# One pool of eight PSUM banks, given out by a table, in a two-layer transformer kernel

## The chip, the cores and the metric

The kernel runs on one core of one Trainium2 chip. The metric is device time in microseconds (us) of one execution. TensorE (PE) does the matrix products and writes them to PSUM, an accumulator of eight banks, each 512 fp32 values wide on 128 partitions; PEld in a profile is its weight load. VectorE (DVE) and ScalarE (ACT) read PSUM and write SBUF; GpSimd (POOL) and the DMA queues, here issued by SyncE (SP), work between SBUF and HBM. Each engine runs its own list of instructions in order, and semaphores tie the lists together.

## The reference

The input is x of 8 batches, 512 tokens, 256 channels, in fp32. Four sublayers follow, each of the form

```
x = x + layernorm(sublayer(layernorm(x)))
```

1. Attention with 16 heads of 16 channels. Keys and values come from a 128-wide down projection; a 32-wide rotary score, shared by all heads, is added; causal softmax; output projection.
2. A dense layer 256 to 1024 to 256 with ternary weights, a low-rank addition and a squared ReLU.
3. A mixer: a short causal convolution, cosines and sines of 32 x 8 values at 8 angles each, weighted running sums over the tokens, a contraction with queries, a gate, an output projection.
4. A dense layer 256 to 1024 to 256 with ReLU and biases.

## The kernel before, in words

Everything is tiled to 128 partitions. A batch passes through four chains of items. Chain a is attention, chain d the dense products and norms of sublayers 2, 3 and 4, chain m the mixer's elementwise work, chain p the preparation of the weights at the start. Attention of batch b runs beside the first dense layer of batch b-1 and the second of batch b-2, roughly. `chains` lists the items of each chain; `PARTS` says on which engine an item has work; `MERGE` is a table written out by hand that interleaves the chains for each engine ("a5 d a2" means five items of a, one of d, two of a). `merged` turns it into the engine's order, and nothing at run time alters that order.

An attention batch has 40 score units (four groups of heads, ten units each). A unit n passes through these steps:

- S (L948, PE): scores into a bank; needs the stacked operands by DMA.
- the reduction (L1439, DVE): adds the base scores and the mask, writes SBUF, finds the row maximum, and so ends the reading of that bank.
- exp (L1203, ACT), in SBUF.
- T (L956, PE): transposes of the exps into another bank, three units behind S.
- the copy of T to SBUF (L1210 on ACT; in batch 0 the odd units by L1378 on DVE).
- PV (L974, PE): the product with the values, summed over a group in one bank, then copied to SBUF by ACT (L1215).
- OT (L983, PE): transposes of these sums back, read by DVE (L1452, L1453).

After the last unit come attnT, out (L883), ystats (ACT squares, L1146), sum (DVE, L1359), and the next batch's norm, xT (L856) and projections (L873). The dense chain fills banks by L865 (transposes), L873 and L883 (products), and empties them by ACT (L1130, L1225, L1250, L1286) or DVE (L1359, L1394, L1547). The mixer's gather (L1042) sums two halves into one bank, read by the gate (L1530).

PSUM is one tensor of eight banks. `plan_banks` gives each opening its bank. Attention turns in banks 0, 1, 2 (in batch 0 its S, T and OT turn in 0, 1, 2, 4, 5), chain d turns in 4, 5, 6, PV always has bank 3, the mixer's memory always bank 7. Each bank has two semaphores, filled and drained. `may_fill` makes PE wait until the previous use of the bank was drained; `is_filled` makes a reader wait for the fill. PV and the mixer have signals of their own (`pv_done`, `o_copied`, `gathered`).

The variance of each layernorm is made by ACT squares whose accumulated sum is wanted and whose elementwise output is not. `spread` writes that unread output over some buffer: x1 for the y-squares, xnd for most, x2 for the last. So these squares carry waits that protect the buffer: ystats waits for f_sum of the batch before, fystats and oystats for g_sum (POOL's last sum, L792) of earlier batches.

Of the kernel before, what the change touches and what calls it, by code (L numbers as in the profile page):

```python
# [13 lines left out]
P = 128  # L14
B, T, D = 8, 512, 256
# [150 lines left out]

MERGE = {
# [12 lines left out]
    "act":  # L180
# [16 lines left out]
    "dve":  # L197
# [13 lines left out]
    "pool":  # L211
# [28 lines left out]

def plan_banks():

    place, uses = {}, {}

    def use(b, name, bank):
        uses[bank] = uses.get(bank, 0) + 1
        place[b, name] = (bank, uses[bank])

    last = {"a": 2, "d": 6, "first": 2}

    def names(item, n):
        pairs = {"xT": "xT", "attnT": "aT", "out": "y", "oout": "oout"}
        if item in pairs:
            return [pairs[item] + "0", pairs[item] + "1"]
        if item in ("ckv", "qr", "kr", "total"):
            return [item]
        if item in ("q", "k", "v", "base", "S", "T", "OT", "fxT", "fc", "fproj", "zxT", "gxT", "gc", "gproj"):
            return [f"{item}{n}"]
        if item == "query":
            return [f"q_{n}"]  # L260
        return [f"z{n}" if n < RH else "zs"] if item == "z" else []
# [10 lines left out]
    for b in range(B):  # L272
        use(b, "mem0", 7), use(b, "mem1", 7)
# [1424 lines left out]
```

## Time and profile before

| | |
|---|---|
| median of 3 runs | 1405.61 us (1403.63 to 1407.16) |
| profiled execution, span from first to last instruction | 1405.9 us |
| PE, DVE, ACT, POOL busy | 1216.6, 1089.1, 1052.2, 333.9 us |
| mean granted TensorE clock over the span | 0.936 |
| DMA | 101.65 MB, mean 72 GB/s |

The profiled execution is one run of the same program under the hardware profiler; its span is the only time given for it. A busy PE is matmul time with modelled ends, so it is an upper figure. A wait is written as "waiting line <- releaser", with the total, the number of times and the longest; the releaser is the instruction whose semaphore came last. Names such as work, ps and xnd are tensors: work holds most of attention's and the mixer's buffers, ps is PSUM.

### The profile page before, as it was taken

What the parts mean: (1) busy time and instruction counts of PE and PEld (TensorE: products, weight loads), DVE (VectorE), ACT (ScalarE), POOL (GpSimd) and SP (SyncE); (2) the same over time, 40 slices, a digit from 0 to 9 for tenths busy, and PEclk for the clock granted to TensorE, in tenths of its full rate; (3) what the DMA queues carried; (4) which work ended last, traced back from release to release, by engine and by line L of the source; (5) the groups of instructions that cost most, each with busy time, mean ns of one, the idle gap of its engine ahead of it and who ended that gap; (6) DMA issues with size and microseconds to landing.
All of it is one profiled execution on the core that took longest, in us unless ns stands there. A gap on an engine that the chain in (4) does not pass through costs nothing.

```text
span 1405.9 us, 23146 instructions
## 1 busy us (share of the span) xinstructions
PE 1216.6 (87%) x8060; PEld 778.2 (55%) x8060; DVE 1089.1 (77%) x2259; ACT 1052.2 (75%) x2103; POOL 333.9 (24%) x317
## 2 busy tenths in 40 slices
PE   5889885999899988998799989999899988977347
PEld 2575653465556754675556755666566655534224
DVE  3683388788788979889788989898688988887830
ACT  4675788797959878797859888788949887458522
POOL 3944110520133102320124112310133110510101
PEclk9799996999999999999999999999999999998669
DMA  8504141514142123521333041523151140031100
GB/s 254 113 9 102 27 130 42 115 31 116 46 102 72 23 75 88 126 46 41 98 91 82 24 128 28 132 44 103 38 120 38 26 131 28 23 96 50 37 0 15
DMA packets 72084, 101.65 MB, mean 72 GB/s; under 512 B 10640, under 2 KB 44064, under 8 KB 71968
## 3 DMA queue, kind: packets, MB, share of 16 engines
q1 hardware_dynamic: 71968, 100.16, 27.3%
q8 instruction: 66, 1.08, 0.3%
q14 instruction: 50, 0.41, 0.1%
HBM read 74.44 MB, written 25.69 MB: 71 GB/s over the span
## 4 chain that ended last, share of the span: by engine, by line
PE 54%; DVE 16%; ACT 16%; issue 6%; POOL 5%; SPq 1%; DMA 1%; POOLq 0%; DVEq 0%; ACTq 0%
PE ps L873 19%; PE ps L883 15%; PE ps L956 5%; DVE work L1516 4%; ACT work L1203 4%; PE ps L1042 4%; DVE work L1439 3%; PE ps L974 3%; PE ps L948 3%; ACT work L1210 3%; DVE work L1507 2%; ACT xnd L1146 2%; DVE work L1525 2%; PE ps L865 1%; DVE work L1394 1%
## 5 line engine op out<-in xcount | busy, mean ns | idle before, releaser
L1516 DVE TENSOR_TENSOR_SCAN work<-work 128x512 f32<-128x512 f32 x256 | 313.1, 1255 | 39.5 <-ACT work L1270 37.8
L1203 ACT ACTIVATE work<-work 128x384 f32<-128x384 f32 (+3 forms) x512 | 264.4, 559 | 54.6 <-DVE work L1439 52.7
L1439 DVE CUSTOM_DVE_ANT_0 work<-ps,work 128x384 f32<-128x384 f32 (+3 forms) x512 | 228.0, 486 | 90.8 <-PE ps L948 87.0
L752 POOL TENSOR_TENSOR later_norms<-later_norms,singles 128x2 f32<-128x2 f32 x112 | 97.0, 867 | 768.9 <-ACT xnd L1146 465.4
L956 PE MATMUL ps<-ident,work 128*128 128x128 f32 x1280 | 203.4, 285 | 21.4 <-DVE work L1439 10.2
L956 PEld LDWEIGHTS ps<-ident,work 128*128 128x128 f32 x1280 | 151.8, 145 | 84.5 <-issue 35.3
L1210 ACT COPY work<-ps 128x512 f32<-128x512 f32 x300 | 169.9, 573 | 7.8 <-PE ps L956 7.3
L1525 DVE TENSOR_TENSOR work<-work 128x1024 f32<-128x1024 f32 x128 | 160.0, 1250 | 4.3
L948 PE MATMUL ps<-work 96*128 96x384 bf16 (+3 forms) x512 | 124.1, 310 | 38.7 <-ACT work L1210 32.1
L873 PE MATMUL ps<-led_xTd,wf 128*128 128x512 f32 x256 | 120.3, 621 | 3.9 <-issue 3.9
L873 PE MATMUL ps<-led_xTd,wfc 128*128 128x512 f32 x256 | 118.0, 596 | 0.0
L883 PE MATMUL ps<-wpr,hid 128*128 128x256 f32 x512 | 115.4, 385 | 2.5 <-POOL hid L772 2.5
L883 PE MATMUL ps<-wf,hid 128*128 128x256 f32 x512 | 114.8, 385 | 0.8 <-issue 0.8
L883 PEld LDWEIGHTS ps<-wf,hid 128*128 128x128 f32 x512 | 98.7, 194 | 15.9 <-issue 2.5
L883 PEld LDWEIGHTS ps<-wpr,hid 128*128 128x128 f32 x512 | 97.4, 193 | 17.2 <-POOL hid L772 3.6
L1507 DVE SCALAR_TENSOR_TENSOR work<-work,smalls 128x512 f32<-128x512 f32 x128 | 95.2, 785 | 6.4 <-ACT work L1261 4.8
L772 POOL TENSOR_TENSOR hid<-hid 128x512 f32<-128x512 f32 x64 | 79.8, 1259 | 84.6 <-ACT hid L1225 84.5
L1266 ACT ACTIVATE work<-work 128x1024 f32<-128x1024 f32 x64 | 67.1, 1055 | 40.3 <-DVE work L1507 40.1
L974 PE MATMUL ps<-work 128*32 128x128 f32 x2560 | 94.8, 288 | 0.0
L1042 PE MATMUL ps<-work,sel 128*32 128x512 f32 x512 | 67.2, 646 | 31.7 <-DVE work L1525 31.6
L948 PEld LDWEIGHTS ps<-work 96*128 96x128 bf16 x512 | 42.7, 99 | 93.2 <-ACT work L1210 43.1
L873 PEld LDWEIGHTS ps<-led_xTd,wf 128*128 128x128 f32 x256 | 49.4, 199 | 62.2 <-issue 62.1
(176 smaller groups left out, 1950.7 us busy)
## 6 DMA issues: line engine op xcount, KB each, us to landing
work<-values SPq DMA_DIRECT2D x64, 256.0 KB, 3.1
work<-ratios SPq DMA_DIRECT2D x64, 256.0 KB, 3.2
scratch<-work SPq DMA_DIRECT2D x32, 384.0 KB, 4.7
work<-scratch SPq DMA_DIRECT2D x64, 192.0 KB, 3.9
work<-scratch SPq DMA_DIRECT2D x64, 128.0 KB, 4.2
x_in<-x SPq DMA_DIRECT2D x8, 512.0 KB, 6.7
work<-scratch SPq DMA_DIRECT2D x64, 64.0 KB, 4.3
values<-work SPq DMA_DIRECT2D x16, 256.0 KB, 3.2
```

Source lines behind the costliest of these rows:

```text
L873: i = mm(dst, l, r, start=j == 0, stop=j == len(pairs) - 1)
L883: i = mm(ps[:, bank(b, name), t * D:(t + 1) * D], lhs[:, j, tt * P:(tt + 1) * P], rhs[:, j, :], start=j == 0, stop=j == n_k - 1)
L948: i = mm(out_of(b, name)[:, at:at + nk], stack[0:SROWS, hg % 2, 0, j, qt * P:(qt + 1) * P], stack[0:SROWS, hg % 2, 1, j, 0:nk], start=True ...
L956: i = tr(ps[:, bank(b, name), t * P:(t + 1) * P], sc[:, n % 4, t * P:(t + 1) * P], ident[:])
L974: i = mm(ps[32 * j:32 * j + 32, PV, qt * P:(qt + 1) * P], v_all[:, v0:v0 + 32], pt[:, (hg * UNITS + u) % 6, at + t * P:at + (t + 1) * P], ...
L1042: i = mm(ps[l * W:(l + 1) * W, bank(b, f"mem{quad}"), :], sel[:], ring[:, at, m, :], start=half == 0 and m == 0, stop=half == 1 and m == M ...
L1203: i = s_.activation(part_of, part_of, ACT.Exp, scale=-1.0, bias=nmax[:, row:row + 1])
L1210: s_.copy(pt[:, n % 6, 0:nk], out_of(b, name)[:, 0:nk]).then_inc(*drains(b, name))
L1439: i = v_.tensor_tensor_reduce(sc[:, n % 4, at:at + nk], out_of(b, name)[:, at:at + nk], base_of(qt), -SCORE_SCALE, BIG, ALU.add, ALU.min, ...
L1507: i = v_.scalar_tensor_tensor(ring[:, SIN_HALF[r], m, :], kvr[:, slot, :], turns[:, r, m:m + 1], whole[:, COS_HALF[r], m, :], ALU.mult, AL ...
L1516: v_.tensor_tensor_scan(ring[:, at, m, :], pwr[:, slot, :], ring[:, at, m, :], 0.0, ALU.mult, ALU.add).then_inc(*scanned.one)
L1525: v_.tensor_tensor(both, both, qc[:, half * MH:(half + 1) * MH], ALU.mult).then_inc(*mixed.one)
```

## The change

A string of 1160 digits, `BANKS`, names the bank of each opening in PE's order, over all chains. `plan_banks` walks PE's merged order and takes one digit for every opening, PV and the mixer's memory among them, which then are uses like the others. It counts uses and fills of a bank apart, because PV and the gather still announce their fills by pv_done and gathered. o_copied is gone; the copy of the sums is now a drain of PV's bank. Of the 1152 uses with a predecessor, 374 follow a use by another chain.

The unread squares go to halves of hid or xTa whose tokens PE has read already. The waits for f_sum (in ystats) and g_sum (in fystats, oystats) go; znorm and gnorm, which write xnd, get the g_sum waits, and the copies of xT get a wait for the y-squares of the batch before. `MERGE` is broken into lines of another length; its words are the same, so every engine's order is unchanged.

```diff
+BANKS = (
+    "0123450123450123450123450213402514035401345014530241530412341024310432154032140524015420142503412504"
...
+    "756402137564213705642137056213756042137560421375602143756021")
...
+def bank_names(item, n):
+    pairs = {"xT": "xT", "attnT": "aT", "out": "y", "oout": "oout"}
+    if item in pairs:
+        return [pairs[item] + "0", pairs[item] + "1"]
...
+    if item == "PV":
+        return [f"PV{n // len(SUMS)}"] if n % len(SUMS) == 0 else []
+    if item == "gather":
+        return [f"mem{n // 2}"] if n % 2 == 0 else []
+    return [f"z{n}" if n < RH else "zs"] if item == "z" else []
...
 def plan_banks():
-    last = {"a": 2, "d": 6, "first": 2}
...
-                last[chain] = (last[chain] + 1) % 3 if chain == "a" else 4 + (last[chain] - 3) % 3
-                use(b, name, last[chain])
-    for b in range(B):
-        use(b, "mem0", 7), use(b, "mem1", 7)
-    return place, uses
+    place, uses, fills, digits = {}, [0] * 8, [0] * 8, iter(BANKS)
+    for chain, b, item, n in merged("pe"):
+        for name in bank_names(item, n) if chain != "p" else []:
+            bank = int(next(digits))
+            uses[bank] += 1
+            fills[bank] += item not in ("PV", "gather")
+            place[b, name] = (bank, uses[bank], fills[bank])
+    return place, uses, fills
...
         def may_fill(pe, b, name):
-            i, n = place[b, name]
+            i, n, _ = place[b, name]
             need(pe, drained[i], 0, n - 1)
...
                     if k == 0:
-                        need(pe, o_copied, b, hg)
+                        may_fill(pe, b, f"PV{hg}")
...
-                    need(pe, o_copied, b, n + 1)
+                    is_drained(pe, b, f"PV{n}")
...
+            def done_with(tokens_first, h):
+                return lambda t: tokens_first[:, t % 2, h * T // 2:(h + 1) * T // 2]
...
                 if item == "ystats":
                     is_filled(act, b, f"y{n}")
-                    need(act, f_sum, b - 1, 2)
-                    spread(3, n, pair_of(b, "y"), x1, y_stats)
+                    spread(3, n, pair_of(b, "y"), done_with(xTa, n), y_stats)
...
                 if item == "fystats":
                     is_filled(act, b, f"fproj{n}")
-                    need(act, g_sum, b - 2, 2)
-                    spread(1, n, pair_of(b, "fproj"), xnd, f_stats)
+                    spread(1, n, pair_of(b, "fproj"), done_with(hid, n), f_stats)
...
                 if item == "xT":
+                    need(act, y_stats, b - 1, 2)
                     copy_T(b, "xT", xTa)
...
-                    s_.copy(osb, ps[:, PV, :]).then_inc(*o_copied.one)
+                    s_.copy(osb, out_of(b, name)).then_inc(*drains(b, name))
...
                 if item == "znorm":
+                    need(act, g_sum, b - 2, 2)
...
                 if item == "gnorm":
+                    need(act, g_sum, b - 1, 2)
```

zstats, oystats, gstats and gystats are turned to hid in the same way as fystats; fstats still writes xnd.

## Rows read from the trace of the kernel before

**Rows 1.** Page part 1: busy time of each engine, share of the span, instructions.

```profile
PE 1216.6 (87%) x8060; PEld 778.2 (55%) x8060; DVE 1089.1 (77%) x2259; ACT 1052.2 (75%) x2103; POOL 333.9 (24%) x317
```

**Rows 2.** Busy time by stretch: us, engines with instructions, clock, DMA share, GB/s.

```profile
200.00:250.00 50.00, 26.93 (x251) 19.50 (x250) 43.03 (x85) 45.45 (x81) 6.25 (x6) 0.76 0.13 43
250.00:1150.00 900.00, 841.75 (x5836) 540.39 (x5836) 766.13 (x1622) 737.55 (x1478) 196.94 (x188) 0.97 0.30 75
1150.00:1406.00 256.00, 177.32 (x656) 104.61 (x653) 169.69 (x186) 136.66 (x253) 43.01 (x40) 0.83 0.12 39
```

**Rows 3.** Page part 4: chain that ended last, shares by engine.

```profile
PE 54%; DVE 16%; ACT 16%; issue 6%; POOL 5%; SPq 1%; DMA 1%; POOLq 0%; DVEq 0%; ACTq 0%
```

**Rows 4.** PE's waits, whole span: line, releaser: total us, times, longest.

```profile
PE ps L865 <- ACT xnd L1137: 38.7, 13, 7.4
PE ps L948 <- ACT work L1210: 32.1, 35, 11.7
...
PE ps L956 <- DVE work L1439: 10.2, 17, 1.9
PE ps L956 <- ACT work L1210: 9.6, 16, 1.8
PE ps L983 <- ACT work L1210: 7.9, 9, 1.1
...
PE ps L956 <- ACT work L1203: 0.9, 3, 0.5
```

**Rows 5.** PE's waits from 250 to 1150 us, the four kinds on banks.

```profile
PE ps L948 <- ACT work L1210: 11.3, 20, 1.3
...
PE ps L956 <- DVE work L1439: 8.3, 16, 1.6
PE ps L956 <- ACT work L1210: 6.4, 12, 1.0
PE ps L983 <- ACT work L1210: 6.0, 7, 1.1
```

**Rows 6.** PE's waits from 200 to 250 us, the longest.

```profile
PE ps L948 <- ACT work L1210: 16.1, 6, 11.7
```

**Rows 7.** Timeline of PE: start, us, instruction; T33 of batch 0.

```profile
85.75 0.60 PE L956 MATMUL ps<-ident,work 128*128 128x128 f32 x4
```

**Rows 8.** Timeline of DVE: copy of T31 of batch 0.

```profile
84.80 0.68 DVE L1378 COPY work<-ps 128x512 f32<-128x512 f32 x1
```

**Rows 9.** Timeline of PE: S39 of batch 1 (brackets: idle time before).

```profile
231.71 0.61 PE L948 MATMUL ps<-work 96*128 96x256 bf16 x2 [11.67 <-ACT work L1210]
```

**Rows 10.** Timeline of ACT: copy of T32, next exps, copy of T34, batch 1.

```profile
212.09 0.59 ACT L1210 COPY work<-ps 128x512 f32<-128x512 f32 x1
...
230.28 0.91 ACT L1203 ACTIVATE work<-work 128x384 f32<-128x384 f32 x2
231.09 0.56 ACT L1210 COPY work<-ps 128x512 f32<-128x512 f32 x1
```

**Rows 11.** Timeline of PE: first and last of seven bank waits, and OT0.

```profile
164.45 0.39 PE L948 MATMUL ps<-work 96*128 96x512 bf16 x1 [0.75 <-ACT work L1210]
...
174.13 0.66 PE L983 MATMUL ps<-ident,work 128*128 128x128 f32 x4 [0.93 <-ACT work L1210]
...
175.41 0.66 PE L956 MATMUL ps<-ident,work 128*128 128x128 f32 x4 [0.40 <-ACT work L1210]
```

**Rows 12.** Timeline of ACT: copy of the sums for OT0, copy of T13.

```profile
172.19 0.61 ACT L1215 COPY work<-ps 128x512 f32<-128x512 f32 x1
...
174.75 0.60 ACT L1210 COPY work<-ps 128x512 f32<-128x512 f32 x1
```

**Rows 13.** Waits of DVE and ACT, whole span: total us, times, longest.

```profile
DVE work L1439 <- PE ps L948: 87.0, 72, 11.7
...
DVE x L1359 <- POOL later_norms L752: 27.5, 15, 7.1
...
ACT xnd L1146 <- DVE x L1359: 8.6, 11, 2.0
```

More of the change, by code:

```diff
@@ L164 @@
 }
+BANKS = (
+    "0123450123450123450123450213402514035401345014530241530412341024310432154032140524015420142503412504"
+    "1534015234023167540236174052631740526317402536714235071436570461375403652703451627314265134271654301"
+    "5762340157306543176054132675043172504367250364725063472560341725603417263450716235740637516345716435"
+    "2146753216725147251476215472163742651347025314720534172506314275620137562401375621374056213740526374"
+    "0256740357263025364210375412370452130756243175604213506415326451627431276431746137416037514026537102"
+    "4571246537012463516703245610732456107324510372415037245735471304651326073561023765120746315027630412"
+    "6034716034761540671345613051605610546017640531740615406123574120673541206735412067354106735401673541"
+    "3725064173526014372064132706431250467125403275602375062370512750167560753607325602745621403765210436"
+    "2513046257130462571304257130245713257032415703614065273416025103765210736201354602354610243612064312"
+    "4063150236410534015234107253104726513042675314067534120675341675203416752043175624017562410751465024"
+    "1365720146750216457206347510635416234516234561320465132056124061240651420651436024513760251376450213"
+    "756402137564213705642137056213756042137560421375602143756021")
 MERGE = {
     "pe":
[11 rows of a table removed]
-    "act":
[16 rows of a table removed]
-    "dve":
[13 rows of a table removed]
[10 rows of a table added]
+    "act":
[15 rows of a table added]
+    "dve":
[12 rows of a table added]
     "pool":
[2 rows of a table removed]
+        "a p a4 p8 a3 d2 a4 d15 a3 d2 a4 d16 a7 d18 a3 d4 a2 d a2 d17 a d4 a2 d2 a4 d16 a d4 a2 d2 a4 d20 a7 d22 a2 "
+        "d34",
     "sp":
[3 rows of a table removed]
+        "d a14 d2 m3 d m5 d2 m9 a7 d m4 d2 m3 d m6 a3 m a2 m3 d3 a2 d2 m d m6 d m6 a m a4 m3 d3 a2 d m4 d2 m4 d m6 a3 "
+        "m a2 m2 d3 a2 d m4 d2 m4 d m7 a3 m a d a m d2 a2 d m4 d2 m4 d m5 a3 m a2 m2 d3 m a2 d m4 d2 m4 d m9 d5 m d "
+        "m4 d m12 d4",
 }
@@ L238, in turn_on_act @@
     return b in (0, B - 1)
-def plan_banks():
[L243 to L247, printed above, removed]
-    last = {"a": 2, "d": 6, "first": 2}
[L251 to L261, printed above, removed]
-    for chain in "ad":
-        for b, item, n in chains()[chain]:
-            for name in names(item, n):
-                if chain == "a" and b == 0 and item in ("S", "T", "OT"):
-                    last["first"] = (last["first"] + 1) % 5
-                    use(b, name, (0, 1, 2, 4, 5)[last["first"]])
-                    continue
-                last[chain] = (last[chain] + 1) % 3 if chain == "a" else 4 + (last[chain] - 3) % 3
-                use(b, name, last[chain])
-    for b in range(B):
-        use(b, "mem0", 7), use(b, "mem1", 7)
-    return place, uses
@@ new lines, in bank_names @@
+def bank_names(item, n):
+    pairs = {"xT": "xT", "attnT": "aT", "out": "y", "oout": "oout"}
+    if item in pairs:
+        return [pairs[item] + "0", pairs[item] + "1"]
+    if item in ("ckv", "qr", "kr", "total"):
+        return [item]
+    if item in ("q", "k", "v", "base", "S", "T", "OT", "fxT", "fc", "fproj", "zxT", "gxT", "gc", "gproj"):
+        return [f"{item}{n}"]
+    if item == "query":
+        return [f"q_{n}"]
+    if item == "PV":
[3 more added lines that the diff above has]
+    return [f"z{n}" if n < RH else "zs"] if item == "z" else []
@@ L277 @@
+def plan_banks():
+    place, uses, fills, digits = {}, [0] * 8, [0] * 8, iter(BANKS)
[5 more added lines that the diff above has]
+            place[b, name] = (bank, uses[bank], fills[bank])
+    assert next(digits, None) is None
+    return place, uses, fills
 class Signal:
@@ L304, in sandwich_kernel @@
                     c_ident, c_rope, c_mask, c_dist, c_sel, c_carry, out, scratch, values, ratios, rates):
-    place, bank_uses = plan_banks()
+    place, bank_uses, bank_fills = plan_banks()
     with ExitStack() as ctx:
@@ L440, in sandwich_kernel @@
         ps = ctx.enter_context(nc.psum_tensor("ps", [P, 8, 512], F32))
-        PV = 3
-        filled = {k: signal(f"bank{k}_filled", 0, 1, n) for k, n in bank_uses.items() if k != 7}
-        drained = {k: signal(f"bank{k}_drained", 0, 1, n) for k, n in bank_uses.items()}
+        filled = [signal(f"bank{k}_filled", 0, 1, n) for k, n in enumerate(bank_fills)]
+        drained = [signal(f"bank{k}_drained", 0, 1, n) for k, n in enumerate(bank_uses)]
         x_loaded = signal("x_loaded", 1, 16)
@@ L562, in is_filled @@
         def is_filled(eng, b, name):
-            i, n = place[b, name]
+            i, _, n = place[b, name]
             need(eng, filled[i], 0, n)
         def is_drained(eng, b, name):
-            i, n = place[b, name]
+            i, n, _ = place[b, name]
             need(eng, drained[i], 0, n)
@@ L973, in do @@
                                 u, at = place_of[j]
-                                i = mm(ps[32 * j:32 * j + 32, PV, qt * P:(qt + 1) * P], v_all[:, v0:v0 + 32],
+                                i = mm(ps[32 * j:32 * j + 32, bank(b, f"PV{hg}"), qt * P:(qt + 1) * P], v_all[:, v0:v0 + 32],
                                        pt[:, (hg * UNITS + u) % 6, at + t * P:at + (t + 1) * P],
@@ L1141, in pair_of @@
                 return lambda t: ps[:, bank(b, f"{tag}{t // 2}"), t % 2 * D:(t % 2 + 1) * D]
+            def done_with(tokens_first, h):
+                return lambda t: tokens_first[:, t % 2, h * T // 2:(h + 1) * T // 2]
             def spread(chain, h, src, unused, stats):
                 for t in tokens_of(h):
-                    i = s_.activation(unused[:, t, :], src(t), ACT.Square, scale=1.0 / D ** 0.5, bias=shift,
+                    i = s_.activation(unused(t), src(t), ACT.Square, scale=1.0 / D ** 0.5, bias=shift,
                                       accum_out=spreads[chain][:, t:t + 1])
@@ L1158, in do @@
                         is_filled(act, *((b - 2, "gxT1") if b > 1 else (0, "zxT1")))
-                    spread(1, n, lambda t: x1[:, t, :], xnd, f_stats)
+                    spread(1, n, lambda t: x1[:, t, :], lambda t: xnd[:, t, :], f_stats)
                 if item == "fystats":
                     is_filled(act, b, f"fproj{n}")
-                    need(act, g_sum, b - 2, 2)
-                    spread(1, n, pair_of(b, "fproj"), xnd, f_stats)
+                    spread(1, n, pair_of(b, "fproj"), done_with(hid, n), f_stats)
                 if item == "zstats":
                     need(act, f_sum, b, n + 1)
-                    spread(1, n, lambda t: x2[:, b % 2, t, :], xnd, f_stats)
+                    spread(1, n, lambda t: x2[:, b % 2, t, :], done_with(hid, n), f_stats)
                 if item == "oystats":
                     is_filled(act, b, f"oout{n}")
-                    need(act, g_sum, b - 1, 2)
-                    spread(2, n, pair_of(b, "oout"), xnd, o_stats)
+                    spread(2, n, pair_of(b, "oout"), done_with(hid, n), o_stats)
                 if item == "gstats":
                     need(act, o_sum, b, n + 1)
-                    spread(2, n, lambda t: x3[:, t, :], xnd, o_stats)
+                    spread(2, n, lambda t: x3[:, t, :], done_with(hid, n), o_stats)
                 if item == "gystats":
                     is_drained(act, b, f"gproj{n}")
-                    spread(2, n, lambda t: xnd[:, t, :], x2[:, b % 2], o_stats)
+                    spread(2, n, lambda t: xnd[:, t, :], done_with(hid, n), o_stats)
                 if item == "centre":
@@ L1212, in do @@
                     need(act, pv_done, b, n + 1)
+                    name = f"PV{n // len(SUMS)}"
                     if n >= len(SUMS):
                         is_filled(act, b, f"OT{n // len(SUMS) - 1}")
-                    s_.copy(osb, ps[:, PV, :]).then_inc(*o_copied.one)
+                    s_.copy(osb, out_of(b, name)).then_inc(*drains(b, name))
                 if item == "attnT":
```

1 line of the change is left out of this document (removed), and 82 rows, old and new, of the table MERGE.

## The prediction

> **What bounds the kernel now.** I read the page's first part, then busy time by stretch, then PE's waits. PE is busy 87% of the span, DVE 77%, ACT 75% [rows 1]. From 250 to 1150 us, where all chains run side by side, PE has 841.8 of 900 us, DVE 766.1 and ACT 737.6 [rows 2]: PE is nearest to full, but DVE and ACT are no more than 75 to 105 us behind it, and each engine takes its work in a fixed order. The chain that ended last is PE for 54% and DVE and ACT for 16% each [rows 3], so the bound changes hands: dense products hold PE, then a burst of softmax work holds ACT or DVE.
>
> Then PE's waits by line [rows 4]. A score step (S, L948) needs its stacked operands, by DMA, and a bank; where ACT's copy of a transposed tile (L1210) releases it, it waited for the bank. A transpose (T, L956) needs ACT's exp (L1203) and a bank; released by L1210 or by DVE's reduction (L1439), it waited for the bank. OT (L983) needs the copy of the sums (L1215); released by L1210, again the bank. These four rows, 32.1 + 10.2 + 9.6 + 7.9 = **59.8 us**, are PE's idle time for want of a bank. 11.3 + 8.3 + 6.4 + 6.0 = 32.0 of it fall into 250 to 1150 us [rows 5], 16.1 into 200 to 250 us alone [rows 6], where ACT has 45.5 and DVE 43.0 of 50 us and PE 26.9 [rows 2]. PE's wait for the norms before the dense transposes (38.7, L865) [rows 4] is no bank's and stays.
>
> **The change, part by part.** *The table.* Attention turned in three banks, the dense chain in three, PV and the mixer had one each. Now every opening takes the bank that the table names: 1160 uses, 1152 with a predecessor. Counted in openings in PE's order, a bank came back after 4 (median) and now after 7, for S and T alone likewise 4 and 7. Instructions, their sizes and every engine's order stay, so nothing is added to PE, DVE or ACT but waits of another content.
>
> Can a new handover hold PE up? I laid the table's 1152 handovers over this trace's semaphore times. None has its reader finish after the fill that now needs it began; half have 4 us or more to spare. The closest is T33 of the first batch: it starts at 85.75 us [rows 7], and DVE's copy of T31 ends at 84.80 + 0.68 = 85.48 [rows 8]. So the old schedule already obeys the new waits; with unchanged durations no step can be later than before. I price the new waits at 0; the bounds are 0 and the slower rival's price below.
>
> *What the 59.8 us give back.* For each bank wait the table names a predecessor that had been read earlier. The longest shows it: S39 of batch 1 starts at 231.71 after 11.67 us [rows 9] behind T34's copy, which ended at 231.09 + 0.56 = 231.65 [rows 10]; now it follows T32, whose copy ended at 212.09 + 0.59 = 212.68 [rows 10]. But the next transposes need exps that begin only at 230.28 [rows 10], because ACT is in a run of mixer work. PE would do one S 11 us early and stand there again. Of the 16.1 us I take **2**; the ends are 0 and 4.5, ACT's own idle time in those 50 us [rows 2].
>
> The other 59.8 - 16.1 = 43.7 us come as short waits in bursts. The burst of batch 1 has seven, from 0.75 us at 164.45 to 0.40 at 175.41, 3.69 us together [rows 11]. Without them PE runs ahead until it meets a result. Here that is OT at 174.13 [rows 11]: it needs the copy of the sums, done at 172.19 + 0.61 = 172.80 [rows 12]. So PE can be 1.33 us early there, and with the 0.40 us behind OT it leaves the burst 1.73 us early: 47% of 3.69. What is late next is ACT: its copy of T13 ended only at 174.75 + 0.60 = 175.35 [rows 12], and the exps and copies stand in one row on it. I take this share for all: 0.47 x 43.7 = **20.5 us**. The ends are 0 (ACT or DVE holds every burst) and 43.7 (PE holds all of it).
>
> *The clock.* From 250 to 1150 us the granted clock averages 0.97 [rows 2]; at two levels, 1.2 and 2.4 GHz, that is 0.06 x 900 = 54 us at the lower one. If all of it came from bank waits and were PE's time, 27 us would be the end above; 0 is the end below. Many of those stretches lie at norms or batch changes, so I take **3**.
>
> *DVE* waited 87.0 us for S [rows 13]. That gets shorter, but counts only through the bursts above, and is not added again.
>
> *The squares.* ACT's squares write over places already read (halves of hid and xTa) in place of x1, x2 or xnd. Shape and count stay. The removed waits were on sums of batches past; ACT's squares are held by DVE's sums 11 times for 8.6 us, all of them squares into xnd whose input is that very sum [rows 13], and no row has a square waiting for POOL's last sum (L792). Gain 0. The waits on that sum move to znorm and gnorm, later in the same order: 0. New is that the copies of xT wait for ACT's own squares, seven times; each ends within one of ACT's operations, bounded by its 0.61 us copy [rows 12], so at most 4.3 us. xT also waits for PE's transposes, which hide it: 0. Without that cover it would be the 4.3.
>
> **Sum.** 2 + 20.5 + 3 = 25.5 us. The profiled execution has a span of 1405.9, 0.3 above the median of the runs shown (1405.61), so I use it as it stands: 1405.9 - 25.5 = **1380 us**. A measurement of this kernel tells about 0.3% (4.2 us) from no change.
>
> **The rivals.**
> *All waits go* (chance 0.17). If PE is the real bound in the bursts, 43.7 + 4.5 + 3 = 51.2 us return: about 1355. For it speaks that PE is the busiest engine [rows 1]; against it that the waits end with ACT copies in an unbroken row on ACT. The Trainium skill, "Perfetto Trace Analysis", section "Identifying Performance Opportunities", says that a gap which keeps repeating on the engine that ought to be full can mean too few PSUM buffers; by that rule the result would be this one. The trace has the gaps, but also the busy reader behind them.
>
> *The wait only moves* (0.26). PE goes ahead by one or two fills, then waits for the exp of the next T or for the copy before OT, and the lead is lost at the batch's end, where out and the next batch need attention's last copy. Then only a few tenths a burst remain: taking one burst for each of the 32 groups of ten S steps, and 0.2 us each, 6 us: about 1399. One in three of these cases is no change that can be told. For it speaks the 11.67 us wait [rows 9, 10]; against it that dense products, not exps, often stand next on PE. The Trainium skill, "PSUM — Partial Sum Buffer", section "Engine vs sequencer instructions", says that ScalarE's and VectorE's queues are strict first in, first out, and that matmuls start in program order; by that rule a free bank helps the next instruction alone. The trace agrees: S39 waits at the head of PE's order while nothing behind it starts.
>
> *A dense reader holds attention* (0.05, slower). 374 of the handovers now cross chains. Banks of y, fproj and oout are read last by DVE's sums (L1359), which wait for POOL's powers: 15 times, 27.5 us [rows 13]. If such a bank were the next one an S needs, PE would wait out that time too, and nothing would be won: 1405.9 + 27.5 = 1433. It decides once a sum comes later than the fill that inherits its bank, which no handover of the old timing shows.
>
> *The forecast* has the remaining 0.52, from about 1368 to 1390: the share of 43.7 runs from a quarter to three quarters, 11 to 33 us, with the 5 of the other two terms.
>
> **Numbers.** Forecast, all-go and two thirds of only-moves are faster: 0.52 + 0.17 + 0.17 = 0.86. A third of only-moves is the same: 0.09. Slower: 0.05. The range takes in forecast, all-go down to 1354 and most of only-moves, up to 1402.
>
> **What would show it.** Right: the four bank rows fall from 59.8 to under 15 us; T's waits for exp (L956 after L1203, now 0.9 us [rows 4]) and OT's after L1215 grow to some 10 to 25; DVE's 87.0 us wait for S shrinks; PE's busy time stays within some 15 us of 1216.6. In 200 to 250 us PE still idles some 20 us, now before a T. All-go: those result waits stay small. Only-moves: they grow by about what the bank rows lose. Slower: S or T released by L1359 or L1394. I am wrong in kind if a bank row stays above 30 us.

## The result, and the profile after

The changed kernel takes **1393.92 us** (median of 4 runs, 1391.91 to 1395.58); the kernel before, run beside it, 1404.92. The ratio is 0.992 with a 95% interval of 0.9905 to 0.9935: about 11 us faster, within the range that was given and with the sign that was forecast, but less than half of the 25.5 us that the sum came to. That it lies in the range is owed to the rivals: the forecast by itself ended at 1390, and the range went on to 1402 for the sake of *the wait only moves*.

The bank waits did what was forecast. TensorE's waits over the whole span of the kernel after (waiting line, releaser, total, times, longest; S is now L953, T L961, PV L979, OT L988, the exp L1210, ACT's copy of T L1217, the copy of the sums L1223, the norms L1142):

```profile
PE ps L870 <- ACT xnd L1142: 48.7, 20, 7.0
...
PE ps L961 <- ACT work L1210: 22.8, 17, 15.1
PE ps L979 <- ACT work L1217: 12.0, 17, 1.9
...
PE ps L878 <- ACT xTa L1130: 10.5, 4, 4.6
PE ps L988 <- ACT work L1223: 7.3, 8, 2.0
...
PE ps L888 <- POOL hid L777: 6.2, 6, 2.4
...
PE ps L961 <- ACT work L1217: 0.6, 2, 0.4
PE ps L953 <- ACT work L1217: 0.5, 1, 0.5
```

The last two rows are all that is left of waits for a bank: 1.1 us of 59.8 [rows 4]. (One more row puts the mixer's small product, L1028, 1.5 us behind a copy of T; but T's copies are not the readers of its bank there, and the copy that it needs, L1135, ends at 503.94 + 0.59 = 504.53 us, right before it starts at 504.62.) Above them stands what took their place. T waits 22.8 us for exps (0.9 before), OT 7.3 for the copy of the sums (1.5), and PV 12.0 for the copies of T, a row that did not exist before. The dense transposes wait 48.7 us for norms (38.7). The page of the kernel after, its busy times and its chain:

```profile
PE 1196.9 (86%) x8060; PEld 774.7 (56%) x8060; DVE 1086.3 (78%) x2259; ACT 1050.2 (75%) x2103; POOL 338.9 (24%) x317
...
PE 47%; DVE 20%; ACT 16%; issue 8%; POOL 6%; DMA 2%; SPq 2%; POOLq 0%; DVEq 0%; ACTq 0%
```

Take TensorE's busy time from the span: 1405.9 - 1216.6 = 189.3 us idle before [rows 1], 1391.7 - 1196.9 = 194.8 after. **The idle time did not fall at all**; 58.7 us of bank waits went, about as much came back as waits for results, and the 14.2 us by which this profiled span is shorter stand in the busy time, which fell by 19.7. Busy time is more than work: a group of four transposes is drawn 0.60 us long, but where nothing stops TensorE the next row starts 0.43 us after it (160.94 to 161.37 us); where TensorE stops behind it, all 0.60 count. Fewer stops make less of that. A smaller part is the clock, whose mean over the span rose from 0.936 to 0.940: at two levels that is some 180 us at the lower one before, 2 x (1 - 0.936) x 1405.9, and some 167 after, and a row at the lower level is drawn longer.

Busy time by stretch (window, its length, PE, PEld, DVE, ACT, POOL, granted clock, DMA share, GB/s), against [rows 2]:

```profile
200.00:250.00 50.00, 24.49 (x249) 17.58 (x247) 43.19 (x83) 44.68 (x80) 6.85 (x6) 0.83 0.13 43
250.00:1150.00 900.00, 832.07 (x5852) 542.97 (x5853) 772.72 (x1637) 745.30 (x1499) 203.68 (x191) 0.97 0.30 77
```

and the waits of TensorE in the first of them, and DVE's for S over the span:

```profile
PE ps L961 <- ACT work L1210: 16.2, 5, 15.1
```

```profile
DVE work L1449 <- PE ps L953: 79.8, 50, 12.4
```

In 200 to 250 us nothing was won: 16.1 us for banks [rows 6] became 16.2 us for exps. S39 now runs early and T37 stands for 15.1 us behind ACT's mixer work.

Where the lead goes is seen by following one step. The first row of out (wo) in batches 2 and 7, in the kernel before:

```profile
384.87 3.62 PE L883 MATMUL ps<-wo,xTa 128*128 128x256 f32 x16
...
1158.09 4.97 PE L883 MATMUL ps<-wo,xTa 128*128 128x256 f32 x16
```

and in the kernel after:

```profile
385.20 3.62 PE L888 MATMUL ps<-wo,xTa 128*128 128x256 f32 x16
...
1148.38 5.53 PE L888 MATMUL ps<-wo,xTa 128*128 128x256 f32 x16
```

At the end of batch 2 nothing is left of what three batches of attention had gained; by batch 7 the lead is 9.7 us.

The worked example of the prediction shows how. Batch 1's burst begins 2.8 us earlier than before. TensorE's rows in it (start, length, operation, and in brackets the wait ahead of the row):

```profile
163.30 1.09 PE L979 MATMUL ps<-work 128*32 128x128 f32 x32 [1.02 <-ACT work L1217]
...
166.47 0.65 PE L979 MATMUL ps<-work 128*32 128x128 f32 x16 [0.65 <-ACT work L1217]
...
170.12 0.63 PE L988 MATMUL ps<-ident,work 128*128 128x128 f32 x4 [0.95 <-ACT work L1223]
...
173.12 1.13 PE L1028 MATMUL ps<-led_xTd,wzs 128*32 128x132 f32 x16 [1.49 <-issue]
174.19 1.12 PE L961 MATMUL ps<-ident,work 128*128 128x128 f32 x4
175.23 1.94 PE L979 MATMUL ps<-work 128*32 128x128 f32 x32
```

The bank waits of [rows 11] are gone, and four others stand there: twice PV for T's copies, OT for the sums, and the mixer's small product. The profile names no releaser for the last; the copy that it needs is the second of these rows of ACT:

```profile
171.94 0.60 ACT L1217 COPY work<-ps 128x512 f32<-128x512 f32 x1
172.40 0.62 ACT L1135 COPY led_xTd<-ps 128x512 f32<-128x512 f32 x1
```

The first is T13's copy, which ends at 172.54, and ended at 175.35 before [rows 12]: 2.8 us earlier, the lead that the burst came with, and no more. Then 32 matmuls of PV take 1.94 us where the same shape took 1.09 us at 163.30. The windows on both sides of 172.5 us say why:

```profile
160.00:172.50 12.50, 8.94 (x105) 6.72 (x102) 7.45 (x33) 12.30 (x29) 0.70 (x1) 1.00 0.31 64
172.50:179.30 6.80, 6.18 (x60) 4.42 (x61) 2.70 (x13) 4.19 (x11) 0.00 (x0) 0.50 0.09 24
```

The granted clock fell from 1.00 (2.4 GHz) to 0.50 (1.2 GHz) behind the four waits. In the kernel before, the same burst, shifted by its 2.8 us, ran at 1.00 throughout; its window, and from it the mixer's small product and the S behind the slow stretch:

```profile
162.80:182.80 20.00, 16.32 (x176) 10.86 (x175) 12.13 (x48) 18.73 (x43) 0.69 (x1) 1.00 0.34 73
```

```profile
176.22 0.68 PE L1023 MATMUL ps<-led_xTd,wzs 128*32 128x132 f32 x16
...
180.82 0.38 PE L948 MATMUL ps<-work 96*128 96x512 bf16 x1
```

and that S in the kernel after:

```profile
180.55 0.38 PE L953 MATMUL ps<-work 96*128 96x512 bf16 x1
```

The product was 176.22 - 173.12 = 3.1 us early, the S behind the slow stretch only 0.3. So both take leads here: the next result in the fixed order took what the missing bank waits had given, and the slow stretch took the lead with which the burst had begun. The experiments ask how much of this holds over all batches.

### The profile page after: what moved, and what is told of

Same layout as the page of the kernel before. It is cut to its first block, busy times and chain, and to the rows that moved or that the text cites. A ratio compares the mean times of both kernels' runs of the same rounds, so it can differ in the third digit from the quotient of the medians.

```text
span 1391.7 us, 23141 instructions
## 1 busy us (share of the span) xinstructions
PE 1196.9 (86%) x8060; PEld 774.7 (56%) x8060; DVE 1086.3 (78%) x2259; ACT 1050.2 (75%) x2103; POOL 338.9 (24%) x317
## 4 chain that ended last, share of the span: by engine, by line
PE 47%; DVE 20%; ACT 16%; issue 8%; POOL 6%; DMA 2%; SPq 2%; POOLq 0%; DVEq 0%; ACTq 0%
PE ps L878 19%; PE ps L888 10%; DVE work L1526 7%; DVE work L1449 4%; PE ps L961 4%; PE ps L1047 3%; ACT work L1210 3%; PE ps L979 3%; ACT work L1217 2%; PE ps L953 2%; DVE work L1517 2%; ACT hid L1155 2%; DVE work L1535 2%; DVE work L1404 1%; DVE work L1507 1%
## 5 line engine op out<-in xcount | busy, mean ns | idle before, releaser
L1210 ACT ACTIVATE work<-work 128x384 f32<-128x384 f32 (+3 forms) x512 | 265.0, 560 | 49.8 <-DVE work L1449 48.5
L757 POOL TENSOR_TENSOR later_norms<-later_norms,singles 128x2 f32<-128x2 f32 x112 | 100.6, 900 | 756.6 <-ACT hid L1155 553.4
L961 PE MATMUL ps<-ident,work 128*128 128x128 f32 x1280 | 199.5, 281 | 23.8 <-ACT work L1210 22.8
L961 PEld LDWEIGHTS ps<-ident,work 128*128 128x128 f32 x1280 | 151.2, 144 | 81.6 <-issue 63.0
L1217 ACT COPY work<-ps 128x512 f32<-128x512 f32 x300 | 170.6, 576 | 7.0 <-PE ps L961 6.5
L953 PE MATMUL ps<-work 96*128 96x384 bf16 (+3 forms) x512 | 123.0, 307 | 6.9 <-DMA work<-scratch 6.3
L979 PE MATMUL ps<-work 128*32 128x128 f32 x2560 | 95.1, 288 | 12.1 <-ACT work L1217 12.0
L979 PEld LDWEIGHTS ps<-work 128*32 128x32 f32 x2560 | 69.6, 114 | 30.2 <-issue 27.1
```

What stands on the lines that cost most here:

```text
L953: i = mm(out_of(b, name)[:, at:at + nk], stack[0:SROWS, hg % 2, 0, j, qt * P:(qt + 1) * P], stack[0:SROWS, hg % 2, 1, j, 0:nk], start=True ...
L961: i = tr(ps[:, bank(b, name), t * P:(t + 1) * P], sc[:, n % 4, t * P:(t + 1) * P], ident[:])
L979: i = mm(ps[32 * j:32 * j + 32, bank(b, f"PV{hg}"), qt * P:(qt + 1) * P], v_all[:, v0:v0 + 32], pt[:, (hg * UNITS + u) % 6, at + t * P:at ...
L1210: i = s_.activation(part_of, part_of, ACT.Exp, scale=-1.0, bias=nmax[:, row:row + 1])
L1217: s_.copy(pt[:, n % 6, 0:nk], out_of(b, name)[:, 0:nk]).then_inc(*drains(b, name))
```

## The experiments

Times are medians; the kernel before was run beside each kernel (1404 to 1406 us). The expectations name theories by letters. O: ACT's row, in its order, paces the bursts, and a wait for a bank is the shadow of that row. B: the bank waits have a worth of their own, whoever else is busy. P: TensorE paces. Later, when these had been sorted, C: the clock takes the lead back; F: the next result in the fixed order does.

**1. Which part of the change.** The table alone, with the squares and their waits as before:

```diff
-                    spread(3, n, pair_of(b, "y"), done_with(xTa, n), y_stats)
+                    need(act, f_sum, b - 1, 2)
+                    spread(3, n, pair_of(b, "y"), lambda t: x1[:, t, :], y_stats)
...
-                    need(act, g_sum, b - 1, 2)
```

> The table of banks alone: the unread squares go back to x1, xnd and x2, with their waits. Theory O (order): the whole 11 us of the change come from the banks; PE had idle time for want of a bank, and the squares' waits never held ACT. Expected 1393.9 us, within 3 us. Rival S (squares): the waits on f_sum and g_sum that were removed hold ACT as soon as PE runs ahead, so the squares are needed for the gain: 1398 to 1404 us.

Measured: 1393.0 us, ratio 0.9904 (0.9885 to 0.9923). The squares alone, with the banks as before (the same edit the other way round):

> The squares alone, with the banks of before. Theory O: no row of before has a square waiting for what was removed, so 1404.9 us, within 3 us. Rival S: 1398 to 1401 us.

Measured: 1405.67 us, ratio 0.9997 (0.9985 to 1.0009). The whole gain is the table's, and the squares are worth nothing, as priced.

**2. ACT's load in batch 1.** Half of batch 1's copies of T go to DVE, as batch 0's do, on the table and on the old banks:

```diff
-    return b > 0 or m % 2 == 0
+    return b > 1 or m % 2 == 0
```

> The changed kernel, and in batch 1 the 20 odd copies of T move from ACT to DVE as they stand in batch 0 already. Theory O: in the softmax bursts ACT's unbroken row of exps, copies and norms sets the pace, and the bank waits were only its shadow. 20 copies of 0.58 us, 11.6 us, come off ACT where DVE has room (10.2 of 20 us busy from 160 to 180 us): the changed kernel gains 4 to 9 us more, 1385 to 1390 us, and batch 1's units come earlier from unit 10 on. Rival B (banks were the bound, and their worth was lost to the clock): ACT's copies matter only through the bank, which is free now: within 2 us of 1393.9.

> The kernel before, with the same 20 copies on DVE. Theory O: the relief of ACT works without the new banks too, 3 to 8 us, 1397 to 1402 us; much of the bank waits of batch 1 (about 24 us from 100 to 250 us) goes without any bank being added, save the 11.7 us one. Rival B: the banks hold PE as before, within 2 us of 1404.9.

Measured: 1391.41 us (0.9891, 0.9868 to 0.9914) on the table and 1405.94 (1.0, 0.9983 to 1.0017) on the old banks. Theory O missed both. B's window holds on the old banks; on the table the median lies 0.5 us outside it, and the interval takes in both this window and no change. On the old banks the waits changed rows, L948's fell from 32.1 to 26.5 us and the one for DVE rose from 10.2 to 13.8 [rows 4], and the time stayed:

```profile
PE ps L948 <- ACT work L1210: 26.5, 27, 11.3
PE ps L956 <- DVE work L1439: 13.8, 25, 1.9
```

On the table TensorE did gain 4.2 us on the kernel after inside batch 1's burst, from 1.6 us behind it at 157 us to 2.6 ahead at 180; at 330 us it was 2.0 behind again. The window 285 to 330 us of that kernel, and after it that of the kernel after:

```profile
285.00:330.00 45.00, 40.02 (x322) 29.75 (x320) 35.99 (x87) 37.31 (x81) 6.87 (x6) 0.92 0.13 28
```

```profile
285.00:330.00 45.00, 40.02 (x336) 29.70 (x335) 39.24 (x94) 39.40 (x83) 6.88 (x6) 1.00 0.17 36
```

TensorE is busy for the same 40.02 us in both, but at 0.92 of the clock it got through 322 instructions instead of 336. That pointed to the clock. It isn't the copies' doing, though: the table alone of experiment 1 has the same slow stretches there:

```profile
285.00:330.00 45.00, 40.02 (x320) 29.78 (x319) 36.02 (x87) 37.37 (x81) 6.87 (x6) 0.92 0.13 29
```

**3. Which engine paces.** Each engine in turn was made lighter. ACT: the exps of all tiles but the shortest are made over the last half of their columns, so that half of most softmax numerators is left out; on the table, and on the old banks.

```diff
-                        part_of = sc[:, n % 4, at:at + (qt + 1) * P]
+                        part_of = sc[:, n % 4, at + (qt + 1) * P // 2 * (qt > 0):at + (qt + 1) * P]
```

> The changed kernel with less exp work: in rows of two to four blocks exp covers only the last half of the columns, the first half stays raw (left out: that half of the softmax numerators). That takes about 60 us off ACT (384 score columns fewer in each set of three such rows, at the slope between the 0.40 us row of 128 and the 0.72 us row of 512 columns), spread over all softmax bursts. Theory O (ACT's order paces the bursts): 20 to 35 us fall off, 1359 to 1374 us. Theory P (PE paces: its own order and its rows are what is left): under 8 us, 1386 to 1394.

> The kernel before with the same lighter exp (the first half of those rows left out). Theory O: the bank waits were the shadow of a busy ACT, so they fall from 59.8 to under 30 us without a bank being added, and the time falls by 20 to 35 us; what the pool is worth then (this kernel against the changed one with the same exp) shrinks below 8 us. Theory B (the three banks are a bound of their own): the bank waits stay above 40 us, and the pool is worth 11 us or more.

Measured: 1380.11 us (0.982, 0.9789 to 0.985) and 1391.7 (0.9901, 0.9879 to 0.9922). ACT lost 54 us of work and the time fell by 13.8 and 14.0, between the windows of O and P. The table is worth 11.6 us with the lighter ACT and 11 with the full one: the two add up. On the old banks the bank waits shrank far less than O had said:

```profile
PE ps L948 <- ACT work L1210: 23.6, 28, 12.0
...
PE ps L956 <- DVE work L1439: 11.9, 22, 1.6
PE ps L956 <- ACT work L1210: 7.4, 14, 1.5
```

With OT's 5.6 that is 48.5 us of 59.8. They are not a mere shadow of ACT's load; theory B's numbers hold.

DVE: one half of every other scan of the mixer left out (64 us of DVE's time).

```diff
+                    cols = slice(0, T // 2 if m == 0 else T)
-                    v_.tensor_tensor_scan(ring[:, at, m, :], pwr[:, slot, :], ring[:, at, m, :], 0.0,
+                    v_.tensor_tensor_scan(ring[:, at, m, cols], pwr[:, slot, cols], ring[:, at, m, cols], 0.0,
```

> The changed kernel with half of every other running sum left out (columns 0 to 255 of 512 where m is 0), some 75 us off DVE (128 times about 0.6 us). Theory O and theory P both: DVE is second in the bursts and first only in the mixer's tail: 10 to 20 us, most of it behind 1150 us. Theory D (DVE's order paces what is left): 30 us or more, and PE's waits for exps fall too.

Measured: 1380.32 us (0.9826, 0.9805 to 0.9847), 13.6 off, and most of it before 1150 us, not in the last stretch as expected.

TensorE in the bursts: 1536 of the 2560 matmuls of PV left out (only the last block of each sum is made), at 1.09 / 32 us each some 52 us.

```diff
-                        for t in range(qt + 1):
+                        for t in (qt,):
```

> The changed kernel with 1536 of the 2560 small PV matmuls left out (only the last block of each row of blocks is summed), about 54 us off PE, all in the softmax bursts. Theory O: PE waits longer instead, under 12 us fall off, 1382 to 1394. Theory P: 30 us or more, 1364 or less.

Measured: 1387.46 us (0.9871, 0.9849 to 0.9893): 6.5 off, in O's window.

TensorE in the dense stretches: half of the contraction of each fc product left out, 128 rows of 512 columns, some 58 us if each takes twice what a 256-column row of wo takes (3.62 / 16 us).

```diff
-                            [(wfc[:, c, n * P:(n + 1) * P], xd_c[c]) for c in range(DC)])
+                            [(wfc[:, c, n * P:(n + 1) * P], xd_c[c]) for c in range(1)])
```

> The kernel after with one of the two matmuls of each fc product left out (half of that contraction, 64 products), about 59 us of TensorE's rows where it works through dense products. Theory F (all three engines share the bound and the order hands it round, so 54 to 64 us off any one of them gave 14 us): 1376 to 1384 us. Theory P (TensorE paces the dense stretches, as its busy share of 92% from 250 to 1150 us suggests): 30 us or more off, under 1364 us. If the low clock follows a less busy TensorE, as with the lightened bursts, under 8 us: above 1386.

Measured: 1388.19 us (0.9871, 0.9842 to 0.99): 5.7 off, too little for theory F's number and far too little for P's; the window for a low clock that follows a less busy TensorE, above 1386, holds. Its stretch 250 to 1150 us and two of its waits:

```profile
250.00:1150.00 900.00, 804.71 (x5768) 531.34 (x5767) 775.76 (x1636) 744.51 (x1501) 202.26 (x190) 0.96 0.30 76
```

```profile
PE ps L888 <- POOL hid L777: 18.2, 6, 9.0
PE ps L953 <- DMA work<-scratch: 17.6, 4, 5.3
```

TensorE comes early and waits, for POOL 12 us more than in the kernel after and for the operands' DMA 11 us more; its busy time fell by 39 us and its idle time rose to 1389.3 - 1158.1 = 231 us. The mean clock fell from 0.94 to 0.926 here, and to 0.924 with the lighter bursts. So **the busiest engine is the one whose work is the cheapest**: 54 us off ACT or 64 off DVE give 14 us, 52 or 58 off TensorE give 6. What the order takes of that and what the clock takes isn't separated: 0.94 to 0.924 is 2 x 0.016 x 1388 = 44 us more at the lower level, and no run here holds the clock with a lighter TensorE.

Both ACT and DVE lightened, with the two edits above (the expectation says every eighth scan; it is every other one):

> The kernel after with ACT and DVE lightened together (the exps of all but the first kind of tile over half their columns, and every eighth scan over half of its tokens; what is left out is half of most softmax numerators and a part of the scans). Alone they gave 13.8 and 13.6 us. Theory F, the bound is shared and handed round in a fixed order: the gains add up, 24 to 32 us off the kernel after, 1362 to 1370 us. If each engine hid the other (both had to be faster for a burst to end earlier): 40 us or more off, under 1354. If both gains were the same stretch: under 18 us, above 1376.

Measured: 1369.18 us (0.9751, 0.9734 to 0.9769), 24.7 off, against 13.8 + 13.6 = 27.4: the gains add up within the noise, as F had it. The bound is handed from engine to engine; neither ACT nor DVE alone is the pace.

**4. The clock.** Extra matmuls of the identity with constant weights stand in TensorE's waits of 1.4 us and more. They go into the bank that the waiting step has been given already and are overwritten by it. WARM is a table of 32 steps with a number of matmuls for each; first with 512 columns.

```diff
             def do(b, item, n):
+                if (b, item, n) in WARM:
+                    name, times = WARM[b, item, n]
+                    may_fill(pe, b, name)
+                    for _ in range(times):
+                        mm(out_of(b, name), ident[:], wfc[:, 0, 0:T], start=True, stop=True)
```

> The kernel after, with 230 extra matmuls (identity by 512 columns of wfc) put at 32 places where its trace shows TensorE waiting 1.4 us or more; each set goes into the bank that the waiting step has been given and is overwritten by it, so no result changes. They take some 108 us of TensorE's time inside 121.5 us of its waits. Theory C (the lead that the table gives is taken back by TensorE's low clock after its few, longer waits): the granted clock stays at 1.00 behind the filled waits, the low-clock time after 60 us falls from 149 to under 60 us, the lead of 2.8 us with which batch 1's first burst begins is kept to its end, and the time falls by 10 to 25 us: 1369 to 1384 us. Theory F (the lead is lost because TensorE, early or fast, meets the next result in its fixed order): the low-clock time falls as well, but the waits grow by as much and the progress at 1150 us is within 4 us of the kernel after; what is won comes from the last 200 us alone, where little lies beside TensorE: 1384 to 1392 us. If the extra matmuls overrun their waits the time rises above 1394.

> The kernel before with the same kind of extra matmuls, 164 at 23 of its own waits of 1.4 us or more that are for results, not for banks (no extra work fits into a wait for a bank). Theory C: the low clock is what took back the pool's gain, so the kernel before wins much less from this than the kernel after: under half of what the kernel after wins. Theory F: both win about the same, from the last 200 us: 1396 to 1404 us.

Measured: 1433.33 us (1.0199, 1.0173 to 1.0224) and, on the old banks, 1438.07 (1.0237, 1.0213 to 1.0262). The edit was mis-sized. The source line of the first (operation, count, shortest, median and longest in ns, first and last start in us, then the shape with the number of rows sampled for it):

```profile
L934 PE MATMUL ps<-wfc,ident x460: 591/592/889, 171.1 to 1393.3; 128*128 128x512 f32 x154
```

230 matmuls are 460 rows: one in fp32 is two rows in the trace, and the sets overran their waits. The clock nevertheless rose from 0.94 to 0.985. So the same tables once more with 256 columns, half the time each:

```diff
-                        mm(out_of(b, name), ident[:], wfc[:, 0, 0:T], start=True, stop=True)
+                        mm(out_of(b, name)[:, 0:D], ident[:], wfc[:, 0, 0:D], start=True, stop=True)
```

> The kernel after with the same 230 extra matmuls at the same 32 waits, now 256 columns wide instead of 512: in the first try each took two passes of 0.43 us, so these take some 0.43 us each, 100 us in all, inside waits of 121.5 us. Theory C (the low clock takes the lead back): the 2.8 us that batch 1's first burst brings along are kept, as they were in the first try (3.1 us ahead at S20), nothing overruns at T37, and the low-clock time after 60 us falls from 149 to under 60 us; the time falls by 10 to 25 us, 1369 to 1384 us. Theory F (the next result in the fixed order takes it back): the lead is lost by batch 2 all the same, progress at 1150 us within 4 us of the kernel after, and only the last 200 us win: 1384 to 1392 us. Above 1394: some sets still overrun.

Measured: **1377.56 us**, ratio 0.9802 (0.9787 to 0.9817): 16.4 us below the kernel after. Theory C's window holds and F's does not. On the old banks:

> The kernel before with its 164 extra matmuls at 23 waits for results, 256 columns wide instead of 512, some 71 us in waits of 86 us. Theory C: it wins under half of what the kernel after wins by the same (under 8 us). Theory F: both win the same, from the last 200 us: 1396 to 1403 us.

Measured: 1393.94 us (0.9927, 0.9911 to 0.9943): 11 us, more than C's 8 and too much for F's window as well. There the longest wait, S39's for a bank, had been left empty; the next kernel fills it too, through the bank of the first gather:

```diff
+    (1, 'S', 39): ('mem0', 22),
```

> The kernel before with its filled waits and, new, 22 extra matmuls ahead of S39 of batch 1, written into the bank of the first gather, which is free there: they fill the 10.2 us that S39 waits for a bank. The low-clock stretches at 220 to 237 us should go. Theory C (with the clock held on both sides the table is worth 16 us, of which the clock takes 5 back): 1391 to 1395 us, as without this set. If the difference of 16.4 was mostly that stretch at the low clock: 1388 us or less.

Measured: 1392.98 us (0.9926, 0.9912 to 0.9939), no further gain, as C had it here. Its waits for banks are still there, in many short pieces:

```profile
PE ps L980 <- ACT work L1242: 20.2, 34, 1.4
...
PE ps L988 <- ACT work L1242: 10.3, 16, 1.8
...
PE ps L1015 <- ACT work L1242: 8.0, 9, 1.1
...
PE ps L988 <- DVE work L1471: 7.3, 17, 1.1
```

And those of the table with filled waits, for results:

```profile
PE ps L904 <- ACT xnd L1181: 16.7, 22, 2.1
...
PE ps L1018 <- ACT work L1256: 12.0, 17, 1.9
PE ps L1000 <- ACT work L1249: 10.2, 18, 1.3
```

The first row of out in batch 7, on the old banks with filled waits and then on the table with filled waits:

```profile
1156.62 3.69 PE L909 MATMUL ps<-wo,xTa 128*128 128x256 f32 x16 [0.35 <-issue]
```

```profile
1137.36 3.69 PE L922 MATMUL ps<-wo,xTa 128*128 128x256 f32 x16 [0.34 <-issue]
```

With filled waits the table's lead there is 19.3 us; without, it was 9.7. Filling the waits moved this step by 1.5 us on the old banks and by 11.0 on the table (from one trace each; with the squares alone, which are worth nothing, it starts at 1154.77 us, 3.3 earlier than in the kernel before); behind it, where little lies beside TensorE, the rest of the program took 235.1 us on the old banks (247.8 with empty waits) and 237.9 on the table (243.3). In batch 1, on the table, the clock behind 172.5 us is now 1.00 and PV takes 1.09 us again; the S that stood at 180.82 and 180.55 us starts at 178.00, so the 2.8 us that the burst brings along are kept. The window, then that S:

```profile
172.50:179.30 6.80, 6.18 (x71) 3.96 (x70) 3.85 (x16) 6.03 (x15) 0.00 (x0) 1.00 0.37 71
```

```profile
178.00 0.38 PE L992 MATMUL ps<-work 96*128 96x512 bf16 x1
```

By the ratios, the table with both sides filled is worth 0.9802 / 0.9926 = 0.9875, or 17.5 us (give or take some 3); as it stands, 11. So about 6 us of the table's worth appear only with the waits filled, give or take some 3 to 4, as far as two sets of extra matmuls, each laid out for its own kernel's waits, can be compared.

That is not because the table's kernel stands at the lower clock for longer. Added up from the clock's records in the four traces, the time at the lower level up to this row of batch 7 is 99.8 us on the old banks and 95.3 on the table, and 51.2 and 44.3 with filled waits. Some 50 us of low clock went on either side, with 1.5 us earlier on the old banks and 11.0 on the table. Read from the old banks' side, a TensorE at full clock runs into bank waits, of which 20.2 + 10.3 + 8.0 + 7.3 = 45.8 us are still there; read from the table's side, the low clock hides a part of what the free banks give. The runs show that each is worth more without the other, and don't choose between the two readings.

Last, filled waits and the shared copies of batch 1 together:

> The kernel after with filled waits (1377.6 us) and with half of batch 1's copies given to DVE, which alone gave 2.5 us (1391.4 against 1393.9), after a lead of 4.2 us in batch 1 of which most was lost behind 290 us, where its trace had two low-clock stretches that the kernel after has not. Theory C: with the waits filled the lead is kept: 1372 to 1375 us. Theory F (ACT's row and the fixed order take it back anyway): 1376 to 1379 us.

Measured: 1374.37 us, ratio 0.9795 (0.9778 to 0.9811), in C's window, but its interval overlaps that of the kernel without the shared copies. Whether their lead is now kept stays open. Both versions beat the kernel before and the kernel after.

## Why the prediction was right and wrong

*Right.* The table's waits cost nothing: no fill is late for a reader of another chain, and the slower rival did not appear. The bank rows fell from 59.8 to 1.1 us (under 15 was forecast). The 200 to 250 us stretch belongs to ACT and gave nothing (2 had been taken). The squares are worth 0, by a run of their own. T's wait for exps grew to 22.8 us, within the 10 to 25 that were named, 16.2 of it in that one stretch; OT's 7.3 fell short of 10. PV's 12.0 for T's copies and the norms' 10.0 more had not been named.

*The step that failed* is "I take this share for all: 0.47 x 43.7 = **20.5 us**". The share was read at the end of one burst, and each burst's gain was added as if it stayed. The bursts and the clock together gave 11 us in place of 20.5 + 3. Three things in the step were wrong. The example itself left out PV: the 0.47 came from OT and the short wait behind it, while PV, which needs T's copies, stands ahead of OT and took up the lead first; the burst gained nothing. A lead that leaves a burst must then pass the next results in order, norms, xT, POOL's squares, the exps behind a run of mixer work, and TensorE alone was early at them; the lightened kernels show what being early on TensorE is worth, 6 us for 52 or 58 us of work, at a lower clock. And in batch 1 four waits in front of such results were followed by 6.8 us at the lower clock, which took the 2.8 us that the burst had brought; with the waits filled they stayed.

*The clock's term* was not borne out as a sum of its own. I added 3 us because fewer waits should mean less of the low clock. From 250 to 1150 us the mean clock stayed at 0.97; over the span it rose from 0.936 to 0.940, and other runs of the kernel before lie between 0.935 and 0.943. What the filled waits show is that the term and the share can't be added: on kernels with filled waits, at a mean clock of 0.980 and 0.979, the table is worth 17.5 us, and as it stands 11. The Trainium skill, "Perfetto Trace Analysis", section "Matmul Optimizations", says that the engine's power follows its use, so that matmuls should come back to back; the filled waits agree, 1393.9 against 1377.6 us. Of the 14.5 us that are missing, about 6 thus appear once the waits are filled on both sides; that the other 8 or so are the share that the order of results takes up is argued from the growth of the result rows and the lightened kernels, and no run isolates it.

*The rivals.* "All waits go" is refuted: the result waits grew, and repeating gaps on the busiest engine went without its idle time falling. That rule of the Trainium skill ("Perfetto Trace Analysis", section "Identifying Performance Opportunities") named the cause of the gaps rightly; with the gaps taken at full price, as this rival took them, it would have given 1355 us. "The wait only moves" comes nearest in the trace: its sign, result rows that grow by about what the bank rows lose, is what the profile shows, 58.7 us gone and 194.8 - 189.3 = 5.5 us more idle. Its price of 6 us was too low, 11 was measured, and about 17.5 with the waits filled on both sides. "PE's busy time stays within 15 us" missed by a little: it fell by 19.7, mostly since a row that ends in a wait is drawn longer.

## What to carry to other kernels

A wait that is taken off one engine is worth what is left after the next result in that engine's order, so follow the lead of one step through several batches before adding bursts up; the busiest engine can be the one whose time is the cheapest. Two gains that hide each other can't be priced one by one: here the same 50 us less of low clock moved a step by 1.5 us on the old banks and by 11.0 on the table. When waits on TensorE become fewer but longer, look at its granted clock behind them. Cheap matmuls in a wait, into a bank that the waiting step owns, gave 16 us here on the table and 11 to 12 on the old banks, with sets sized to end before the wait does.

## What the runs showed of the hardware that was not expected

Less work on TensorE lowered its clock: with 1536 PV matmuls left out the mean granted clock went from 0.94 to 0.924, with half of each fc contraction to 0.926. More work in its waits raised it to 0.979 and made the kernel faster. Waits of 1.02, 0.65, 0.95 and 1.49 us within 11 us stood ahead of 6.8 us at the lower of the two levels. An fp32 matmul of 128x512 is two rows in the trace, so a count of instructions there is twice that of the program.
